# Output phase of an attention block: how many head groups are normalised behind each row tile

### What does this kernel compute?

```python
xn = _layernorm(x, axis=-1)                 # x: 2 x 2048 x 1024
s = _L0_attn_ref(xn, Wq, Wk, Wv, Wo)        # 32 heads of 32, 8 kv heads, rope, causal
g = _silu(_L0_ffn_ref(xn, qw, sw, bias))    # gate: xn @ (qw*sw).T + bias
x = x + s * g
...
attn = jax.nn.softmax(scores, axis=-1)
ctx = jnp.einsum('bhgtk,bhkd->bhgtd', attn, v)
out = ctx.reshape(b, H, t, DH).transpose(0, 2, 1, 3).reshape(b, t, E)
return out @ Wo.T
```

### What was edited?

The next block has 8 head groups to prepare. Before, two were prepared behind each of the four row tiles: groups 0 and 1 behind tile 0, and so on to 6 and 7 behind tile 3. Now it is groups 0 to 2 behind tile 0, 3 to 5 behind tile 1, 6 and 7 behind tile 2, and none behind tile 3. VectorE's and ScalarE's programs are changed alike; the condition on the last subtraction keeps it from being issued twice.

```diff
@@ phase_c
     PER = TT * HALVES
+    UNITS_AT = ((0, 3), (3, 6), (6, HKV), (HKV, HKV))
@@ units (VectorE)
-                if last == HKV:
+                if first < last == HKV:
                     rest_unit(nb, HKV - 1)
@@ VectorE, behind each tile
                     if nb + 1 < NBLK:
-                        units(nb + 1, 2 * t, 2 * t + 2)
+                        units(nb + 1, *UNITS_AT[t])
@@ ScalarE, behind each tile
                     if nb + 1 < NBLK:
                         load_rows(nb + 1, t)
-                    if nb + 1 < NBLK:
-                        for g in range(2 * t, 2 * t + 2):
+                        for g in range(*UNITS_AT[t]):
                             high_unit(nb + 1, g)
```

### Where does the old version spend its time?

The page is one execution under the profiler, slowest core; times in us unless marked ns, Lnnn a source line. Parts: engine busy times, 40 slices in busy tenths (PEclk is TensorE's granted clock), DMA queues, the critical chain, the costliest instruction groups (busy, mean ns, idle before and its releaser), DMA issues. The chain is left out here.

```text
span 3026.7 us, 84068 instructions
## 1 busy us (share of the span) xinstructions
PE 2869.6 (95%) x34400; PEld 1341.1 (44%) x34400; DVE 2294.2 (76%) x5415; ACT 1721.6 (57%) x3084; POOL 1318.6 (44%) x1211
## 2 busy tenths in 40 slices
PE   3699999999979999999999999999999999879999
PEld 3355555555533444444444444444444444234444
DVE  8677777777469988988898898888888889424443
ACT  2232322222114798888879878887987987800110
POOL 1011111111103686686678668667766866800000
PEclk7799999999977999999999999999999999989999
DMA  6231322312340534543453454344345343566774
GB/s 250 81 105 53 99 79 87 105 57 84 85 133 6 113 80 90 109 92 73 99 110 80 90 113 84 81 99 99 81 92 121 76 89 83 129 213 233 240 241 139
DMA packets 187399, 330.62 MB, mean 109 GB/s; under 512 B 71936, under 2 KB 116992, under 8 KB 174464
## 3 DMA queue, kind: packets, MB, share of 16 engines
q1 hardware_dynamic: 159360, 174.11, 19.3%
q0 software_dynamic: 13824, 100.67, 16.7%
q10 hardware_dynamic: 13824, 50.34, 5.0%
HBM read 143.13 MB, written 80.22 MB: 74 GB/s over the span
## 5 line engine op out<-in xcount | busy, mean ns | idle before, releaser
L1049 ACT ACTIVATE prob<-p_sc,exp_scale 128x512 f32<-128x512 f32 (+3 forms) x2560 | 1392.2, 633 | 269.5 <-PE p_sc L1170 257.4
L1085 DVE TENSOR_REDUCE mpart<-p_max 128x1 f32<-128x512 f32 x1536 | 957.6, 681 | 107.2 <-PE p_max L1157 102.5
L1157 PE MATMUL p_max<-ks,qs 96*32 96x512 f16 (+3 forms) x10240 | 859.7, 358 | 31.1 <-DVE ks L1068 12.3
L1170 PE MATMUL p_sc<-qs,ks 98*32 98x512 f16 (+3 forms) x10240 | 848.2, 349 | 9.5 <-ACT prob L1049 6.9
L1185 PE MATMUL p_val<-prob,vs 128*32 128x512 f32 (+3 forms) x5120 | 586.6, 531 | 7.3 <-POOL prob L995 6.2
L1088 DVE CUSTOM_DVE_ANT_0 p_max<-p_max,future 128x128 f32<-128x128 f32 (+3 forms) x1024 | 478.7, 514 | 86.7 <-PE p_max L1157 84.2
L1016 POOL TENSOR_TENSOR total<-prob 128x512 f32<-128x512 f32 x384 | 482.4, 1290 | 136.5 <-ACT prob L1049 131.8
L1016 POOL TENSOR_TENSOR psum<-prob 128x512 f32<-128x512 f32 x384 | 493.9, 1425 | 40.0 <-DMA total<-psum 27.1
L1157 PEld LDWEIGHTS p_max<-ks,qs 96*32 96x32 f16 x10240 | 286.9, 96 | 490.7 <-DVE mpart L1085 236.0
L1170 PEld LDWEIGHTS p_sc<-qs,ks 98*32 98x32 f16 x10240 | 287.2, 95 | 408.0 <-ACT prob L1049 255.7
L682 PE MATMUL acc<-xt,w_qkv 128*128 128x512 f16 x1920 | 430.0, 381 | 1.4 <-ACT xt L606 1.2
(11 more groups left out here) (107 smaller groups left out, 2094.3 us busy)
## 6 DMA issues: line engine op xcount, KB each, us to landing
total<-psum POOLq DMA_DIRECT2D x96, 1024.0 KB, 7.7
qs<-q_pairs SPq DMA_DIRECT2D x192, 128.0 KB, 4.1
xin<-in_x SPq DMA_DIRECT2D x32, 512.0 KB, 4.0
q_pairs<-pair SPq DMA_DIRECT2D x64, 256.0 KB, 3.0
gate<-gout SPq DMA_DIRECT2D x64, 256.0 KB, 2.1
contexts<-craw SPq DMA_DIRECT2D x64, 256.0 KB, 2.1
gin<-gate ACTq DMA_DIRECT2D x32, 512.0 KB, 6.4
x_again<-in_x ACTq DMA_DIRECT2D x32, 512.0 KB, 9.8
```

The costliest lines, as they stand in the source:

```text
L1049: nc.scalar.activation(prob[:, step % P_GEN, h, o:TB], p_sc[n % S_BANKS][:, o:TB], ACT.Exp, scale=c["exp_scale"][:, 0:1]).then_inc(exp_don ...
L1085: nc.vector.reduce_max(into, bank[:, 0:TB], AX.X).then_inc(max_taken, 1)
L1157: ins = nc.tensor.matmul(p_max[n % M_BANKS][w:w + DH, 0:width], qs[u][0:KD, qb, h, t * P + w:t * P + w + DH], ks[u][0:KD, cb * TB:cb * TB ...
L1170: ins = nc.tensor.matmul(p_sc[n % S_BANKS][w:w + DH, o:TB], ks[u][0:KS, kt * P + w:kt * P + w + DH], qs[u][0:KS, qb, h, o:TB], start=True, ...
```

### What were the times without the change?

| what | before |
|---|---|
| median of 3 runs | 3029.81 us (3027.63 to 3035.17) |
| the profiled execution's own time | 3028.41 us |
| its span | 3026.7 us |
| TensorE matmul busy | 2869.6 us (95%) |
| VectorE busy | 2294.2 us (76%) |
| ScalarE busy | 1721.6 us (57%) |
| GpSimd busy | 1318.6 us (44%) |
| first matmul of the output phase | at 2660.64 us |

### What did the forecast say?

TensorE was taken to bound the output phase, stopping only at block starts. Gains of 7 us and 3 us, partly taken back by transfers, left 5 of 10: 3029.8 - 5 = 3025 us, 8 times in 10 between 3015 and 3033.

### Faster or slower?

Change in run time: -0.35%.

The changed kernel takes 3018.72 us (median of 6 runs, 3014.01 to 3021.39) against 3027.70 us of the kernel before beside it (6 runs, 3026.34 to 3035.17). The ratio is 0.9965, with a 95% interval of 0.9952 to 0.9978. The gain is about 9 us.

A forecast was written before the change was run, and what follows sets the result against it.

The forecast's parts named there:

- the middle class: The forecast outcome of a time within 0.3% of the kernel before, given a chance of 0.65.
- Six boundaries wait 1.09 us each, about 7 us.: Later block starts in the output phase: groups ready a tile earlier remove TensorE's wait, 6 x 1.1 = 7 us.
- The last group's data land a few microseconds earlier at the first boundary, worth about 3 us.: First block boundary: VectorE evicts tiles 1 to 3 later, leaving the queue to the contexts, about 3 us gained.
- Transfers take back most of the 7 us.: Later blocks: loads 45.7 us apart fall behind 41.7 us blocks, taking most of 7 us and part of 3 us.
- The other side: VectorE behind late data evicts too late and the banks fill, 3044 us.: Seven output-phase boundaries: four banks fill, TensorE loses two microseconds each, 3044 us; slower by over 0.3% had chance 0.08.

The follow-up runs named there:

- the later part alone: Groups 2, 2, 2, 2 in the first block and 3, 3, 2, 0 in all later ones, against the kernel before: 3021.46 us (0.9982), on another chip 3020.80 us (0.9975).

### Why was the prediction right in its range and too small in its gain?

The forecast was 3025 us, 5 us faster, with a range of 3015 to 3033 and most of the chance on "within 0.3%". Measured were 3018.72 us and 0.35% (0.22 to 0.48%), then on another chip 0.28% (0.17 to 0.38%). The direction held, the forecast gain was little more than half of the measured one, and the middle class got too much of the chance. That the time lies in the range owes something to luck: as shown below, the forecast counted a gain at the first boundary that is hardly in the time, and set too much against the later ones.

**The main cause** of the gain is the wait at the start of every later block, which the new split removes. TensorE needed the last head groups there, while VectorE and ScalarE had begun on them only after the last tile's add. With the new split used from the second block on alone, the kernel took 3021.46 us beside 3028.87 before, and on another chip 3020.80 us beside 3028.48 before and 3019.79 for the whole change. In the first of these, four blocks ran without a gap in 41.44 us each, where they had taken 43.0. With the new split in the first block alone the kernel took 3028.78 us beside 3028.87, no gain that can be told from the noise of about 3 us.

**Step by step:**

- *Six boundaries wait 1.09 us each, about 7 us.* The mechanism was right and the term was too small. A boundary cost 43.0 - 41.44, some 1.5 us, as the one gap that was counted is not all that TensorE loses there; six are about 9 us. Part of the rest is a gap of about 0.25 us before the sixth group (the 18 matmuls of the first six groups took 4.29 us before and 4.05 with the new split): VectorE subtracts a group only after the next group's product, so the sixth group too had to wait for the last tile's add. The groups were held up by VectorE's add and products and also by ScalarE's queue, which issued a store and two loads before it rounded: with the x load left out and the old split the wait fell from 1.1 to 0.38 us (that run moves a fifth less data too).
- *The last group's data land a few microseconds earlier at the first boundary, worth about 3 us.* Blocks are counted from 0, and times from the first matmul of the output phase. The landing moved by 8.5 us (to 53.5 us from 62.0) and block 2 began 9.7 us earlier, three times the forecast. But almost none of it is in the time at the end. With the new split in the first block alone, block 2 began 9.3 us earlier, then waited for its own last groups, and block 3 was only 1.3 us early. The early start is a loan that later blocks repay. The forecast had part of this right (deferred transfers come later) but still counted a share of it as gain. In the kernel before, TensorE's last wait there (6.26 us) was for the seventh group, whose subtraction VectorE issues behind the product of the eighth; so late data of one group held two.
- *Transfers take back most of the 7 us.* True in kind: the chain that ended last went over from TensorE to SyncE's queue and the contexts' transfers, VectorE's wait for contexts grew from 33.2 to 144.9 us, and the five blocks from block 2 on took 219.05 us, 11.8 us more than the 207.2 us with a fifth less traffic. But this took back mainly the loan of the first boundary. Where nothing was borrowed (the split from the second block on), the five blocks took 208.5 us in one profile and 211.5 in the other, against 215.4 before. The step that failed is this set-off: it was charged against the later boundaries' term, of which 7.4 and 7.7 us were left in the time. The pace it rested on, 45.7 us between the last loads of two blocks, was also the longest of the five such intervals from block 2 on (43.8, 43.5, 45.4, 45.7 and 42.9).
- *The other side: VectorE behind late data evicts too late and the banks fill, 3044 us.* The mechanism appeared: TensorE waited for evictions 4.17 us at block 1 and 1.26 us at block 5. At the first boundary this replaced 14.2 us of waits for groups (2.25, 5.70 and 6.26), and at block 5 VectorE was late because it had waited 6.01 us for data.

**How the transfers set the pace.** Call the time from the issue of the loads for a block's last group to the start of that block the lead. In the kernel before it went from 22.4 us at block 2 to 16.6 at block 7. With the new split from the second block on it began at 25.8, as the first boundary was slow, and the blocks without a gap used it up: 25.8, 21.5, 19.0, 12.5, then 13.6 and 13.3. With the whole change it was 12.9 to 13.5 at all six. So about 13 us is where the new split has to wait for data: the borrowed 9.7 us put it there from the start, and its blocks went at the pace of the loads. With a fifth less traffic and the new split the lead grew from 17.1 to 33.4. These loads for block 7 were issued 298.3 us after the first matmul with the whole change and 297.4 with the new split in the first block alone, but block 7 began at 311.61 and at 315.82: the old split in the later blocks needs some 5 us more behind the last load (18.4 in place of 13.3).

The amounts agree. The mean rate from the first matmul to the start of block 7 is 240 GB/s before and after and 239 with the later part alone, by eight equal windows. Over 311.6 and 312.0 us that is 74.7 and 74.5 MB: these two profiled executions reach block 7 at one time with one amount moved, however their first boundary went. In the second pair of profiles block 7 began at 311.9 and 313.7 us.

The rate isn't even. Windows of the changed kernel, with each engine's busy time, the granted clock, the mean busy share of the 16 DMA engines and GB/s:

```profile
2733.00:2740.00 7.00, 7.00 (x34) 3.16 (x33) 4.20 (x6) 0.63 (x1) 0.00 (x0) 1.00 0.45 152
2741.00:2747.00 6.00, 6.00 (x30) 2.70 (x29) 1.29 (x2) 1.26 (x2) 0.00 (x0) 1.00 0.90 311
2748.00:2754.00 6.00, 6.00 (x29) 2.74 (x28) 3.50 (x5) 0.63 (x1) 0.00 (x0) 1.00 0.47 160
2755.00:2761.00 6.00, 3.91 (x18) 1.46 (x17) 4.01 (x7) 1.26 (x2) 0.00 (x0) 1.00 0.92 321
```

In the second and fourth window ScalarE's store and row loads, issued from 2739.67 and from 2754.37 on, ran beside the contexts: 311 and 321 GB/s. In the first and third SyncE's contexts ran alone, with more loads waiting to be issued: 152 and 160 GB/s, the DMA engines half idle. So the pace is not set by full DMA engines all the time: for part of it, one queue works alone at about 155 GB/s. The Trainium skill, "DMA: Bandwidth & Descriptors", section "Specifications", gives about 358 GB/s as the HBM limit of a core; the windows with both queues come to 87 and 90% of it, those with one stay at under half. A shorter stretch of the same trace (2728 to 2730) reached 364 GB/s, so 358 was not a hard limit here. Why one queue alone stops at 155 was not tried.

**What holds the contexts back in the first block.** With the old split and ScalarE's stores and row loads held back until contexts had landed, the last group landed 3.9 us earlier than before. So when one queue issues its transfers changes when those of the other land. By the Trainium skill, "DMA: Bandwidth & Descriptors", section "Issuing engines are not separate DMA queues", DMAs from different engines run on the same 16 engines and interleave; the trace agrees, by those 3.9 us. The kernel took 3027.95 us beside 3028.87, within the measurement's uncertainty. That the held evictions make up the whole 8.5 us of the change is likely and not shown; this run gave under half.

### What carries over to other kernels?

When a trace shows an early gain and later blocks that got slower, don't book the gain where it appears: apply the change to the first block alone and to the rest alone. A start that a backed-up transfer queue makes the later blocks repay is a loan; a wait taken from the compute path of every block is a gain until the transfers become the limit. How far off that is can be read from the lead, the time from the issue of a block's last loads to its start: it shrinks from block to block when the transfers are the slower side, and grows when they have room. And size such a wait by the period of a block with it and without it, not by the one idle gap of the engine.

### What did the runs show of the hardware that was not expected?

- The issue of transfers by ScalarE's queue stood in the way of its own compute: a store and two loads took 1.7 us (2894.05 to 2895.75), and the rounding began 1.2 us after its input was ready. With the x load left out it began 0.4 us after, and TensorE's wait fell from 1.1 to 0.38 us, in a run that also moved a fifth less data.
- One queue's loads alone moved 152 to 160 GB/s at a DMA busy share of 0.45 to 0.47, although more were waiting to be issued; with the other queue's transfers beside them it was 311 to 321 GB/s at 0.90 to 0.92. Here a backed-up queue was no sign that the DMA engines were full.
- Issuing a load on SyncE's queue took 0.5 us when few were under way and up to 8.97 us when many were (the contexts issued 12.7 us after the first matmul in the kernel before), so the queue's own timeline shows when it is backed up.
- TensorE's granted clock fell to 0.50 behind idle times of 2.16 and 4.07 us in the run with the new split in the first block alone. The 174 matmuls that followed took 40.12 us in place of 37.73: an idle gap cost more than its own length.
